# The B and C convolution of a Mamba block as VectorE taps instead of four matmuls with tap-scaled weights

## The diff under test

B and C are projected like x, by one product into 131 columns, and ScalarE copies 393 columns in place of 262 for the taps. ScalarE applies the first tap and the bias to the third group of channels too, and VectorE adds the other three taps to three groups in place of two. The tap-scaled weights go, with their load, their product on GpSimd and the two semaphores; the halving of the B and C columns of the projection goes as well, since the halved convolution weights now stand for it.

```diff
-        WBC = [a[:, 0:2, :].rearrange("p h q -> p (h q)").bitcast(F32).rearrange("p (k n) -> p k n", k=4) for a in QSTW[0:2]]
...
-        XB = [ar([2, 131]) for _ in range(2)]
+        XB = [ar([3, 131]) for _ in range(2)]
...
-        F_PE, F_ACT, F_DVE = 2, 6, 10
+        F_PE, F_ACT, F_DVE = 2, 6, 13
...
-                for d in range(2):
-                    sp.dma_start(WBC[d][:, :, :], convw_bc[d, :, :].partition_broadcast(128)).then_inc(bc_taps[d], 16)
...
 # TensorE, front
-                    for f in range(2):
-                        mm(PS[:, 4 * d, 131 * f:131 * f + 131], Wx[:, d, 128 * f:128 * f + 128], XS[d][:, 0:131],
-                           start=True, stop=True)
-                    for j in range(4):
-                        o = j if d == 0 else 3 - j
-                        k = mm(PS[:, 4 * d, 262:390], WBC[d][:, j, :], XS[d][:, o:o + 128], start=(j == 0), stop=(j == 3))
+                    for f in range(3):
+                        k = mm(PS[:, 4 * d, 131 * f:131 * f + 131], Wx[:, d, 128 * f:128 * f + 128], XS[d][:, 0:131],
+                               start=True, stop=True)
                     k.then_inc(f_pe[d], 1)
...
 # ScalarE, front
-                    A(XB[d].rearrange("p f l -> p (f l)"), PS[:, 4 * d, 0:262], ACT.Copy).then_inc(f_act[d], 1)
-
-                    A(U[d][:, 2, :], PS[:, 4 * d, 262:390], ACT.Identity, bias=ConvB[:, d, 2:3]).then_inc(f_act[d], 1)
+                    A(XB[d].rearrange("p f l -> p (f l)"), PS[:, 4 * d, 0:393], ACT.Copy).then_inc(f_act[d], 1)
                     o = 0 if d == 0 else 3
-                    for f in range(2):
+                    for f in range(3):
                         A(U[d][:, f, :], PS[:, 4 * d, 131 * f + o:131 * f + o + 128], ACT.Identity,
                           scale=ConvW[:, d, f, 0:1], bias=ConvB[:, d, f:f + 1]).then_inc(f_act[d], 1)
...
 # GpSimd, ahead of the first window of an image
-                for d in range(2):
-                    wait_alone(pool, bc_taps[d], 16 * (b + 1))
-                    g_.tensor_tensor(WBC[d], WBC[d], Wx[:, d, 256:384].unsqueeze(1).to_broadcast([128, 4, 128]), ALU.mult).then_inc(bc_weights[d], 1)
...
 # VectorE, once, and taps
-            S.did(v.tensor_scalar(Wx[:, :, 256:384], Wx[:, :, 256:384], 0.5, None, ALU.mult))
...
                     for k in range(1, 4):
                         o = k if d == 0 else 3 - k
-                        for f in range(2):
+                        for f in range(3):
                             if k > 1:
-                                S.settle(S.n - 1)
+                                S.settle(S.n - 2)
                             S.did(v.scalar_tensor_tensor(out=U[d][:, f, :], in0=XB[d][:, f, o:o + 128], scalar=ConvW[:, d, f, k:k + 1], in1=U[d][:, f, :],
                                                          op0=ALU.mult, op1=ALU.add))
```

More of the change, by code:

```diff
@@ L287, in hybrid_kernel @@
         f_dve = [sem(f"f_dve{d}") for d in range(2)]
-        bc_taps = [sem(f"bc_taps{d}") for d in range(2)]
-        bc_weights = [sem(f"bc_weights{d}") for d in range(2)]
         decays_act = [sem(f"decays_act{d}") for d in range(2)]
@@ L319, in hybrid_kernel @@
         CS_PE, CS_ACT = 6, 5
-        F_PE, F_ACT, F_DVE = 2, 6, 10
+        F_PE, F_ACT, F_DVE = 2, 6, 13
         B_ACT, B_DVE = 3, 8
         E_DVE = 1 + NK + 1 + 21
-        N_PREP = 13
+        N_PREP = 12
         N_LOADS = 19
@@ L605, in turn @@
                     pe.wait_ge(b_dve[d], n * B_DVE)
-                    pe.wait_ge(f_dve[d], n * F_DVE + 9)
+                    pe.wait_ge(f_dve[d], n * F_DVE + 12)
                     for f in range(2):
@@ L658, in half @@
                     y_out(n, d)
-                for d in range(2):
-                    wait_alone(pe, bc_weights[d], b + 1)
                 for d in range(2):
@@ L826, in front_silu @@
                 def front_silu(n, d):
-                    act.wait_ge(f_dve[d], n * F_DVE + 6)
+                    act.wait_ge(f_dve[d], n * F_DVE + 9)
                     act.wait_ge(f_act[d], n * F_ACT + 2)
```

## The computation

```python
zxbcdt = x @ in_proj
z, xbc, dt = jnp.split(zxbcdt, [D_INNER, D_INNER + CONV_DIM], axis=-1)
xp = jnp.pad(xbc, ((0, 0), (K - 1, 0), (0, 0)))
conv = sum((xp[:, i:i + l, :] * conv_w[:, i] for i in range(K))) + conv_b
xbc = jax.nn.silu(conv)
xh, Bm, Cm = jnp.split(xbc, [D_INNER, D_INNER + D_STATE], axis=-1)
...
y = _ssd(xh, dt, A, Bm, Cm) + xh * D[None, None, :, None]
yg = y.reshape(b, l, D_INNER) * jax.nn.silu(z)
yn = yg * jax.lax.rsqrt(jnp.mean(yg * yg, -1, keepdims=True) + EPS) * norm_w
return yn @ out_proj
```

## The kernel as it stood

| what | value |
|---|---|
| median of 3 runs | 6938.99 us (6934.38 to 6945.21) |
| profiled execution, its own time | 6928.22 us |
| its span in the profile | 6926.4 us |
| busy share of the span: TensorE, VectorE, ScalarE, GpSimd | 88%, 71%, 53%, 53% |
| busy us from 1300 to 1400 us, inside the Mamba stage: TensorE, VectorE, ScalarE, GpSimd | 96.92, 77.49, 46.58, 39.19 |
| granted TensorE clock in that stretch | 1.00 |

### One profiled run, no edit

The page is one execution under the profiler, slowest core; times in us unless marked ns, Lnnn a source line. Parts: engine busy times, 40 slices in busy tenths (PEclk is TensorE's granted clock), DMA queues, the critical chain, the costliest instruction groups (busy, mean ns, idle before and its releaser), DMA issues.

```text
span 6926.4 us, 123751 instructions
## 1 busy us (share of the span) xinstructions
PE 6077.6 (88%) x31776; PEld 2730.3 (39%) x31776; DVE 4946.3 (71%) x11033; ACT 3701.3 (53%) x7594; POOL 3695.6 (53%) x2309
## 2 busy tenths in 40 slices
PE   6999988996699998899669999889866999988986
PEld 1222226663222222666412222266641222226664
DVE  6878827776687882777768788277767878827776
ACT  1777764441177776444117777644411777764441
POOL 0878873331087887333108788633310978863331
PEclk6999999997599999999759999999975999999997
DMA  1444430000144443000014444300001444430000
GB/s 52 94 91 101 89 82 0 0 0 0 50 92 91 100 90 83 0 0 0 0 50 96 89 102 90 80 0 0 0 8 43 100 90 97 92 77 0 0 0 12
DMA packets 71694, 353.83 MB, mean 51 GB/s; under 512 B 15720, under 2 KB 28912, under 8 KB 32368
## 3 DMA queue, kind: packets, MB, share of 16 engines
q0 software_dynamic: 41472, 302.01, 20.5%
q1 hardware_dynamic: 29808, 46.81, 2.5%
HBM read 12.96 MB, written 8.39 MB: 3 GB/s over the span
## 4 chain that ended last, share of the span: by engine, by line
PE 60%; DMA 12%; issue 10%; DVE 9%; ACT 7%; DVEq 1%; SPq 1%; POOL 1%; ACTq 0%; POOLq 0%
DMA AR<-AR 11%; PE PS L490 10%; PE PS L517 9%; PE PS L466 8%; PE PS L588 3%; PE PS L705 3%; PE PS L619 3%; PE PS L640 3%; PE PS L616 3%; PE PS L584 2%; DVE SM L1107 2%; PE PS L621 2%; PE PS L624 2%; ACT AR L819 2%; PE PS L609 2%
## 5 line engine op out<-in xcount | busy, mean ns | idle before, releaser
L783 ACT ACTIVATE AR<-PS,SM 128x512 f32<-128x512 f32 x4096 | 2493.0, 688 | 1149.8 <-PE PS L517 1030.3
L1107 DVE TENSOR_REDUCE SM<-PS 128x1 f32<-128x512 f32 x4096 | 2542.2, 682 | 616.6 <-PE PS L466 615.2
L950 POOL TENSOR_TENSOR AR<-AR 128x2048 f32<-128x2048 f32 x544 | 2529.9, 4650 | 74.7 <-ACT AR L783 55.2
L466 PE MATMUL PS<-KST,QST 96*128 96x512 f16 x3072 | 1312.4, 430 | 124.1 <-DMA QST<-QS 75.0
L517 PE MATMUL PS<-QST,KST 98*128 98x512 f16 x3072 | 1159.0, 393 | 109.8 <-ACT AR L783 109.7
L490 PE MATMUL PS<-AR,XT 128*32 128x512 f32 x8192 | 1124.7, 622 | 14.2 <-ACT SM L768 12.8
L517 PEld LDWEIGHTS PS<-QST,KST 98*128 98x128 f16 x3072 | 290.9, 98 | 1127.6 <-ACT AR L783 903.3
L814 ACT ACTIVATE AR<-PS 128x262 f32<-128x262 f32 x256 | 99.5, 389 | 930.9 <-PE PS L588 930.9
L947 POOL TENSOR_TENSOR AR<-AR 128x2048 f32<-128x2048 f32 x32 | 144.8, 4525 | 822.2 <-ACT AR L783 527.8
L466 PEld LDWEIGHTS PS<-KST,QST 96*128 96x128 f16 x3072 | 306.9, 100 | 668.4 <-DVE SM L1107 364.2
L978 POOL TENSOR_TENSOR AR<-AR,QS 128x256 f32<-128x256 f32 x256 | 224.8, 878 | 572.7 <-DVE AR L1224 572.7
(11 more groups left out here) (196 smaller groups left out, 8606.2 us busy)
## 6 DMA issues: line engine op xcount, KB each, us to landing
AR<-AR POOLq DMA_DIRECT2D x288, 1024.0 KB, 7.0
KST<-AR SPq DMA_DIRECT2D x48, 256.0 KB, 5.3
QST<-QS SPq DMA_DIRECT2D x288, 32.0 KB, 1.9
X<-x SPq DMA_DIRECT2D x16, 512.0 KB, 5.7
out<-X SPq DMA_DIRECT2D x4, 2048.0 KB, 8.1
SM<-QS SPq DMA_DIRECT2D x96, 32.0 KB, 1.9
QST<-convw_bc SPq DMA_DIRECT2D x8, 256.0 KB, 3.4
QST<-MR SPq DMA_DIRECT2D x48, 4.0 KB, 4.7
```

What stands on the lines that cost most here:

```text
L466: mm(PS[:, c % NM, :], QST[t % 3][0:QROWS, h, 128 * qs:128 * qs + 128], KST[0:QROWS, h, kg * 512:kg * 512 + 512], start=True, stop=True).t ...
L783: A(PR[:, (t * NK + kt) % SLOTS, h, :], PS[:, SCORES + (t * UNITS + u) % NS, :], ACT.Exp, scale=SC[:, 2:3]).then_inc(probs_ready, 1)
L950: g_.tensor_tensor(ACCP, ACCP, probs, ALU.add).then_inc(pool_added, 1)
L1107: v.tensor_reduce(MX[t % 2][:, h * 4 + qs, kg:kg + 1], PS[:, PLACE["max", t, n] % NM, :], AX.X, ALU.max).then_inc(wide_done, 1)
```

## Measured

The edit cost 1.3% of the run time.

The change made the kernel slower: 7034.95 us (median of 4 runs, 7020.23 to 7037.96) against 6942.1 us before (4 runs, 6934.38 to 6954.41), a ratio of 1.0129 with a 95% interval of 1.0113 to 1.0146. The profiled execution took 7032.37 us.

The account below looks back on a forecast made before the run. The prediction took TensorE's chain to bound the Mamba stage: 0.16 us from each of 256 half steps, 41 us, plus 4 us without weight scaling, off 6942.1 us. It forecast 6894 us, between 6848 and 6926 us.

Parts of the forecast that it names:

- the scaling of the weights: Ahead of the Mamba stage: without this work the kernel gains 1 us for each image, 4 us.
- TensorE bounds the stage and its projection gets 0.58 us shorter in a half step: Mamba stage: the chain of waits runs through TensorE almost unbroken; its projection ends 0.58 us earlier in each half step.
- the decays' product: Next in TensorE's list, waiting for VectorE's add: moves up only 0.15 to 0.2 us; 0.16 us per half step taken.
- Three more taps cost VectorE 0.87 us of 1.45 us idle time, some 0.4 us remain, and the tap work stays off the path: VectorE in each half step: taps go from 1.75 to about 2.6 us; with the shorter period some 0.4 us idle remain.
- The strongest way to the other side: VectorE's longer list starts its gating 0.1 us late per half step beyond TensorE's gain: 6965 us; slower had chance 0.11.
- ScalarE gives a little back: ScalarE's copy grows by half, at most 0.20 us on 0.39 us, and one activation gets a scale.

## Afterwards

### Why the prediction was wrong

The main cause of the slowdown is a collision between VectorE and GpSimd that the three added taps brought about. VectorE's product of the chunk's output with the gate (the gating product) has two inputs in SBUF, and it was held whenever it began while a GpSimd operation that reads SBUF was under way. Before the change, GpSimd's decay-step product (1.03 us; it prepares the next chunk's decays from two operands in SBUF) ended 0.11 us before the gating product began. GpSimd's list waits for a VectorE operation that stands behind the taps, so the longer taps moved GpSimd's product onto the gating product, whose median rose from 0.425 to 1.592 us. After the change 242 of the 256 gating products began beside a GpSimd operation that reads SBUF, and every one of them took longer and ended 0.28 to 0.29 us after GpSimd's last of them; the 14 others took 0.43 us. VectorE had 1.45 us to spare in a half step; the taps took 0.70 us of it (1.75 to 2.45 us), and the stall 1.17 us, 1.87 us in all, so VectorE became the bound and the half step went from 7.40 to 7.80 us. Over 256 half steps that is 102 us. Against it stands the scaling of the weights that the change removes: ahead of each image's first projection TensorE waited for GpSimd 17.6 us in sum before and 7.3 us after. That makes 92 us, and 93 us were measured; an agreement this close is in part luck, as the runs of one kernel lie up to 20 us apart.

The Trainium skill, in "SBUF — State Buffer", section "Who interferes with whom", says that a VectorE instruction with two SBUF inputs contends with a GpSimd instruction that reads SBUF, and not with one that only writes it. The runs here agree on both halves: beside GpSimd's reading product the gating product took 1.59 us, beside a memset of the same tile 0.43 us.

Point by point:

- *TensorE bounds the stage and its projection gets 0.58 us shorter in a half step.* The work did shrink: the three products of the new projection take 0.94 us together. The prediction allowed 0.16 us of it to reach the period and 4 us for the scaling of the weights, 45 us in all. After the change TensorE no longer bounded the stage, so this gain did not show. Between two kernels in which the gating product reads one input from PSUM, and so does not stall, the change was worth 65.6 us (6939.18 to 6873.56 us): some 10 us from the scaling, a term sized too low, and about 0.22 us in each half step. That the shorter projection pays once the stall is away is so borne out. What limits the gain is not: in these two kernels the decays' product, from whose wait the prediction took its 0.16 us, stands behind the turn of the gated output, and in the second VectorE is still busy 98% of the time inside the stage.
- *Three more taps cost VectorE 0.87 us of 1.45 us idle time, some 0.4 us remain, and the tap work stays off the path.* This is the step that failed. The taps cost 0.70 us, less than was taken, but the rest of VectorE's list was assumed to keep its lengths, and the gating product alone grew by 1.17 us, so no idle time remained. The prediction counted VectorE's room and did not ask what hangs behind the taps on another engine: the idle time was also what let GpSimd finish first, and only 0.11 us of it could go before the two met. With those three taps alone, added to the kernel before and written to a spare tile, the kernel took 7047.08 us.
- *The strongest way to the other side: the longer VectorE list makes its gating start late, 6965 us.* The direction and the place were right, the mechanism was not: the gating product was held by 1.17 us while it ran, and the half step grew by 0.40 us in place of the 0.1 us that was priced.
- *ScalarE gives a little back.* Its copy of 393 columns takes 0.50 us in place of 0.39 us, within the 0.20 us allowed, and it is not the cause: in the kernel with the three taps alone ScalarE's list was that of before, and the gating product still took 1.59 us; with the memset on GpSimd it took 0.43 us beside the longer copies.

That it is the overlap, and not the load on VectorE, is shown twice. With GpSimd's decay-step product replaced by a memset that reads nothing, VectorE's list unchanged, the kernel took 6861.69 us (it leaves out the decay steps, and the memset is 0.5 us shorter than the product). With all the work kept and the sum that the gating product reads left in PSUM, so that it has a single SBUF input, it took 0.42 us beside a GpSimd operation that reads SBUF, and the kernel 6873.56 us, 161 us less than after the change; the reordering on TensorE that this needs took 7042.11 us by itself. The stall is not gone there: the next VectorE operation with two SBUF inputs was held by 0.62 us, and VectorE has almost no idle time left. How much a schedule with all the work and without any overlap would give was not tried.

What could have been seen in the trace before: the first two gating products of the first Mamba stage took 1.45 and 0.82 us in place of 0.42 us and ended 0.28 and 0.29 us after GpSimd's product, and the longest of the 256 took 1711 ns against a median of 425 ns. VectorE idled only 0.17 and 0.81 us in those two half steps, against 1.45 us in a usual one: where its idle time was short, the gating product was long.

### What to carry to other kernels

Before giving VectorE more work, look at what GpSimd runs beside it: in these kernels a VectorE operation with two SBUF inputs that began while a GpSimd operation read SBUF was held until GpSimd was done. It showed as a longer busy time, not as a wait, so VectorE at 98% was waiting for a part of that. An operation whose longest time in the trace is four times its median can tell of such a margin, as it did here, and idle time in a list is not free if another engine must finish within it. Leaving one of the two inputs in PSUM took the operation out of the conflict; with the reordering that it needs, this cost the kernel before nothing (6939.18 us against 6943.88 us beside it).

### What the runs showed of the hardware that was not expected

- A held VectorE operation of 128x256 ended 0.28 to 0.29 us after the end of GpSimd's operation as the profile has it, in four kernels: the kernel before at the start of the stage, after the change, with the sum in PSUM (there on the silu of the convolved x), and with GpSimd's product moved. The taps of 128x128 that were held in the last of these ended 0.15 us after GpSimd's product (one from 1457.31 to 1458.44, beside a product from 1457.16 to 1458.29). The difference of 0.13 us is also that between two unheld silu products of 128 and 256 columns (0.28 and 0.41 us); so a held operation seems to do its columns after GpSimd's end, which was not tested further.
- The taps and the silu product, which take a per-partition scalar or a constant beside two tensors in SBUF, were held like the plain product: nine taps went from 2.45 to 3.23 us, the silu product from 0.41 to 1.03 us.
- Which of the two began first counted. VectorE's product of the decays (128x512, both inputs in SBUF) began 0.27 us before a GpSimd product that reads SBUF (1453.44 and 1453.71 us after the change) and ended 0.47 us ahead of it, unheld. GpSimd's decay-step product, moved to where a tap had begun before it, took 1.13 us in place of 1.03 us.
- An operation with one input in PSUM and one in SBUF ran at its usual 0.42 us beside a GpSimd operation that reads SBUF.
